# Pair hand-over in the message layers, wider step spacing and a longer row ring in the attention layers of a graph network kernel

**Trace summary.** The page is one execution under the profiler, slowest core; times in us unless marked ns, Lnnn a source line. Parts: engine busy times, 40 slices in busy tenths (PEclk is TensorE's granted clock), DMA queues, the critical chain, the costliest instruction groups (busy, mean ns, idle before and its releaser), DMA issues.

```text
span 7396.0 us, 116092 instructions
## 1 busy us (share of the span) xinstructions
PE 5574.0 (75%) x32977; PEld 4572.4 (62%) x32977; DVE 4508.1 (61%) x13873; ACT 2924.3 (40%) x12251; POOL 4743.0 (64%) x4869
## 2 busy tenths in 40 slices
PE   7988844888888887877867777747777765777774
PEld 6655513777775566766556666646666654667663
DVE  5443323666664577776446777765676765676766
ACT  2545313777773466666322222212222221222221
POOL 1777776777770477777037777717777744777770
PEclk9999999999995799999569889868888876888895
DMA  3111113444441344555024444424444433444441
GB/s 103 40 39 40 31 22 108 124 125 125 125 126 14 99 142 142 143 145 131 7 80 135 125 133 126 133 42 121 130 127 132 128 79 86 134 125 135 125 130 17
DMA packets 389513, 753.22 MB, mean 102 GB/s; under 512 B 101825, under 2 KB 248434, under 8 KB 388122
## 3 DMA queue, kind: packets, MB, share of 16 engines
q0 software_dynamic: 180928, 305.59, 18.9%
q1 hardware_dynamic: 203610, 425.90, 16.9%
q10 hardware_dynamic: 4352, 14.30, 0.7%
HBM read 639.02 MB, written 105.63 MB: 101 GB/s over the span
## 4 chain that ended last, share of the span: by engine, by line
POOL 32%; issue 12%; PE 8%; DVE 7%; DMA 6%; ACT 1%; DVEq 1%; POOLq 0%; SPq 0%; ACTq 0%
POOL AR L508 22%; POOL AR L500 9%; DMA AR<-gtab_d,AR 5%; PE PS L1131 2%; PE PS L1147 1%; DVE AR L1715 1%; PE PS L1144 1%; DMA AR<-ptab_d,AR 1%; DVE AR L1728 1%; DVE AR L1737 1%; PE PS L1004 0%; DMA gtab_d<-AR 0%; PE PS L1121 0%; ACT AR L877 0%; PE PS L1094 0%
## 5 line engine op out<-in xcount | busy, mean ns | idle before, releaser
L508 POOL DMA_INDIRECT AR<-gtab_d,AR x2436 | 2388.6, 981 | 1317.0 <-issue 701.3
L500 POOL DMA_INDIRECT AR<-ptab_d,AR x1624 | 1565.9, 964 | 768.4 <-issue 491.1
L1147 PE MATMUL PS<-AR,ident 128*128 128x132 f32 x4872 | 1150.7, 322 | 456.0 <-DMA AR<-gtab_d,AR 451.6
L1147 PEld LDWEIGHTS PS<-AR,ident 128*128 128x128 f32 x4872 | 856.9, 218 | 588.7 <-DMA AR<-gtab_d,AR 583.0
L1144 PE MATMUL PS<-AR 128*128 x4872 | 1087.3, 309 | 54.6 <-DMA AR<-ste_d 38.0
L876 ACT ACTIVATE AR<-PS 128x8 f32<-128x8 f32 x1218 | 222.4, 183 | 2057.2 <-PE PS L1147 2051.4
L485 POOL DMA_INDIRECT rec_d<-AR x782 | 778.5, 996 | 389.0 <-issue 236.9
L1131 PE MATMUL PS<-AR 128*112 128x132 f32 x4872 | 883.6, 323 | 162.2 <-DVE AR L1715 147.1
L1078 PE MATMUL PS<-AR,ident 128*128 128x160 f32 x3248 | 783.3, 323 | 283.4 <-DMA AR<-ptab_d,AR 277.7
L1715 DVE TENSOR_TENSOR AR<-AR,PS 112x132 f32 x2436 | 707.5, 290 | 426.2 <-DVE AR L1715 325.3
L1144 PEld LDWEIGHTS PS<-AR 128*128 128x128 f32 x4872 | 862.6, 220 | 81.6 <-issue 80.5
(11 more groups left out here) (323 smaller groups left out, 8401.7 us busy)
## 6 DMA issues: line engine op xcount, KB each, us to landing
AR<-ste_d SPq DMA_DIRECT2D x404, 512.0 KB
AR<-nbb_d SPq DMA_DIRECT2D x303, 224.0 KB
ste_d<-AR SPq DMA_DIRECT2D x101, 512.0 KB
AR<-gtab_d,AR POOLq DMA_INDIRECT x2436
AR<-ptab_d,AR POOLq DMA_INDIRECT x1624
nbb_d<-AR SPq DMA_DIRECT2D x101, 224.0 KB
AR<-key_d SPq DMA_DIRECT2D x94, 224.0 KB
rec_d<-AR POOLq DMA_INDIRECT x782, 2.2
```

The source lines that it names most:

```text
L500: e.indirect_dma_start(out=XJ1[:, t % 32, :], out_offset=None, in_=tabs_d[0][:, :], in_offset=off).then_inc(done_, 16)
L508: e.indirect_dma_start(out=xj2(t)[:, t % 4, :], out_offset=None, in_=tabs_d[1][:, :], in_offset=off).then_inc(done_, 16)
L1147: x = e.matmul(o, ident[:, :], xj2(t)[:, t % 4, :], start=False, stop=True, skip_group_check=True)
```

**Old kernel.**

| what | before |
|---|---|
| median of three runs | 7391.13 us |
| the profiled execution: its own time, its span | 7398.04 us, 7396.0 us |
| busy: TensorE, VectorE, ScalarE, GpSimd | 75%, 61%, 40%, 64% of the span |
| message gathers (L500): count, first and last start | 1624, 1204.8 and 3512.1 us |
| attention gathers (L508): count, first and last start | 2436, 3787.4 and 7217.3 us |
| mean of one gather's issue, L500 and L508 | 964 ns, 981 ns |
| granted TensorE clock, 3787 to 4840 us and 4840 to 4886 us | 0.87, 0.55 |

**Reference program.**

```python
def _block(h, src, dst, w, ...):                      # message layer, twice, D = 160
    ecat = concatenate([h[src], h[dst]], axis=-1)
    em = relu(_layernorm(ecat @ wm.T + bm, gm, bem)) * w[:, None]
    msum = segment_sum(em, dst)
    cnt = segment_sum(ones_like(w), dst)[:, None]
    messages = msum / (cnt + 1e-08) * (cnt > 0)
    ...                                               # update of h, node by node

def _gatv2_layer(x, src, dst, edge_e, ...):           # attention layer, three times, 4 heads of 32
    gl, gr = x @ Wl + bl, x @ Wr + br
    xj = gl[src]
    e = leaky_relu(xj + gr[dst] + edge_e, 0.2)
    alpha = einsum('ehc,hc->eh', e, att_w)
    alpha = exp(alpha - segment_max(alpha, dst)[dst])
    alpha = alpha / (segment_sum(alpha, dst)[dst] + 1e-16)
    return segment_sum(xj * alpha[..., None], dst) + bias
```

**Modification.** In the message layers sum, norm, scaling and scatter are handed over by pairs of tiles and no longer by fours; VectorE takes the adds of pair u-3 ahead of the scaling of pair u. In the attention layers a chunk's steps lie three rounds apart (lags 2, 5, 8, 11 and 12 instead of 1, 2, 3 and 4), the exponentials are copied from PSUM to SBUF, the product runs in round i+20 instead of i+13, the scatter in round i+23 instead of i+14, the add in round i+21 instead of i+14 and ahead of the product, the pairs of rows take four PSUM banks instead of three, and the ring of gathered rows holds 32 fours instead of 24. Masks and one-hots are loaded at matching places.

```diff
 # GpSimd, attention
-                        if t >= 96:
-                            w.wait_ge(s_px, quad_at(layer - 2, t // 4 - 24))
+                        if t >= 128:
+                            w.wait_ge(s_px, quad_at(layer - 2, t // 4 - 32))
 # TensorE, messages: rounds of fours, now by pairs within
-                    if 2 <= j:
-                        i = j - 2
-                        w.wait_ge(s_vt, quad_at(l, i))
...
+                    for u in (2 * j, 2 * j + 1):
+                        v_ = u - 4
+                        if 0 <= v_:
+                            w.wait_ge(s_vt, pair_at(l, v_))
...
 # VectorE, messages
-                    if 1 <= j <= NQ:
-                        i = j - 1
-                        w.wait_ge(s_rms, quad_at(l, i))
...
+                    for u in (2 * j, 2 * j + 1):
+                        v_ = u - 3
+                        if 0 <= v_ < 2 * NQ:
+                            w.wait_ge(s_scat, pair_at(l, v_))
...
+                        if 0 <= u < 2 * NQ:
+                            w.wait_ge(s_rms, pair_at(l, u))
...
 # TensorE, attention
-                for j in range(NQ + 14):
+                for j in range(NQ + 23):
                     def pair(u):
-                        if u >= 3:
-                            w.wait_ge(s_relu, pair_at(l, u - 3))
+                        if u >= 4:
+                            w.wait_ge(s_relu, pair_at(l, u - 4))
...
-                    if 14 <= j + 0 and j - 14 < NQ:
-                        scat(j - 14)
+                    if 23 <= j:
+                        scat(j - 23)
                     if j < NQ:
                         pair(2 * j)
                         pair(2 * j + 1)
 # ScalarE, attention
-                    if 13 <= j:
-                        i = j - 13
+                    if 20 <= j:
+                        i = j - 20
...
 # VectorE, attention
-                for j in range(NQ + 14):
-                    for lag, step in ((1, scans), (2, carries), (3, args)):
+                for j in range(NQ + 21):
+                    for lag, step in ((2, scans), (5, carries), (8, args)):
                         c = step_of(j, lag)
                         if c is not None:
                             step(c)
-                    if 13 <= j and j - 13 < NQ:
-                        i = j - 13
+                    if 21 <= j:
+                        add_quad(j - 21)
+                    if 20 <= j and j - 20 < NQ:
+                        i = j - 20
                         w.wait_ge(s_p, quad_at(l, i))
                         done(e.tensor_tensor(
                             PX[:, i % 3, :, :, 0:32], xj2(4 * i)[:, :, 0:128].rearrange("p k (h c) -> p k h c", h=4),
                             PX[:, i % 3, :, :, 32:33].to_broadcast([128, 4, 4, 32]), ALU.mult), s_px)
-                    if 14 <= j:
-                        add_quad(j - 14)
```

More of the change, by code:

```diff
@@ L155, in gnn_program @@
         ring0 = cur[0]
+        xq0 = cur[0]
         XJ = carve(32 * D)
@@ L158, in gnn_program @@
         NBB = carve(16 * B).bitcast(BF16).rearrange("p (g k n) -> p g k n", g=8, k=4)
+        XQ = AR[:, xq0:xq0 + 12 * 528]
+        SQ4 = AR[:, xq0 + 6400:xq0 + 8192].rearrange("p (g k n) -> p g k n", g=4, k=4)
         u0 = cur[0]
@@ L177, in gnn_program @@
         SF, SR, SS = carve(128), carve(128), carve(128)
-        PT = carve(2 * 128).rearrange("p (g n) -> p g n", g=2)
+        PT = carve(128)
+        PB = carve(2 * 128).rearrange("p (g n) -> p g n", g=2)
         CC = carve(2)
@@ L188, in gnn_program @@
         SRC = carve(T).bitcast(I32)
+        WDL = AR[:, cur[0]:cur[0] + 2 * T]
         W = carve(T)
@@ L498, in gpsimd_program @@
                         if t >= 32:
-                            w.wait_ge(s_sum, quad_at(layer, t // 4 - 8))
+                            w.wait_ge(s_sum, pair_at(layer, 2 * (t // 4 - 8) + 1))
                         e.indirect_dma_start(out=XJ1[:, t % 32, :], out_offset=None, in_=tabs_d[0][:, :],
@@ L641, in sync_program @@
                 e.dma_start(tabs_d[1].rearrange("(b p) f -> p b f", p=B), Z132).then_inc(s_tab, 16)
-                for g8 in range(NG + 5):
+                for g8 in range(NG + 9):
                     if l == 0 and g8 == 0:
@@ L649, in sync_program @@
                         read_ste(e, w, l + 2, g8)
-                    if g8 == 0 or g8 % 4 == 2 and g8 // 4 + 1 < NCH:
-                        load_masks(e, w, l, 0 if g8 == 0 else g8 // 4 + 1)
-                    o8 = g8 - 5
+                    if g8 < 2:
+                        load_masks(e, w, l, g8)
+                    elif g8 >= 13 and g8 % 4 == 1 and g8 // 4 - 1 < NCH:
+                        load_masks(e, w, l, g8 // 4 - 1)
+                    o8 = g8 - 9
                     if o8 >= 0:
@@ L823, in scalar_program @@
                                           KEY[:, 32 * c:32 * c + 32].unsqueeze(1).to_broadcast([128, 4, 32]), ACT.Copy), s_k4)
[L824 to L829, removed]
+                    for u in (2 * j, 2 * j + 1):
+                        if u < 0:
+                            continue
+                        w.wait_ge(s_sum, pair_at(l, u))
+                        if u >= 8:
+                            w.wait_ge(s_vt, pair_at(l, u - 8))
+                        for t in (2 * u, 2 * u + 1):
                             w.wait_own()
-                            done(e.activation(JK, PS[(t // 2) % 4][:, (t % 2) * D:(t % 2 + 1) * D], ACT.Square,
-                                              accum_out=SSQ[:, j % 4, kk:kk + 1]))
+                            done(e.activation(JK, PS[u % 4][:, (t % 2) * D:(t % 2 + 1) * D], ACT.Square,
+                                              accum_out=SSQ[:, u % 8, t % 2:t % 2 + 1]))
                         w.wait_own()
-                        done(e.activation(SSQ[:, j % 4, 4:8], SSQ[:, j % 4, 0:4], ACT.Sqrt, bias=eps[:, :], scale=1.0 / D), s_rms)
+                        done(e.activation(SSQ[:, u % 8, 2:4], SSQ[:, u % 8, 0:2], ACT.Sqrt, bias=eps[:, :], scale=1.0 / D), s_rms)
                 for b in range(-1, NB):
@@ L866, in scalar_program @@
                     turn_block(p, b, 0, b % 2, HT1, HT2, False)
-                for j in range(NQ + 14):
+                for j in range(NQ + 20):
                     def relu(u):
@@ L886, in scalar_program @@
                         done(e.activation(FR, FD, ACT.Exp), s_f)
-                    if 12 <= j and j - 12 < NQ:
-                        i = j - 12
-                        w.wait_ge(*nl_sem(l, i))
-                        if i >= 6:
-                            w.wait_ge(s_scat2, pair_at(l, 2 * (i - 6) + 1))
-                        done(e.activation(SQB[:, i % 6, :, 0:B], NBB[:, nb_slot(l, i), :, :], ACT.Copy), s_oh2)
-                    if 13 <= j:
-                        i = j - 13
[L895 to L903, removed]
+                    c = step_of(j, 12)
@@ new lines, in scalar_program @@
+                    if c is not None:
+                        w.wait_ge(s_r, chunk_at(l, c))
+                        done(e.activation(PB[:, c % 2, :], PS[4][:, 0:128], ACT.Copy), s_pb)
+                    if 20 <= j:
+                        i = j - 20
+                        w.wait_ge(*nl_sem(l, i))
+                        if i >= 4:
+                            w.wait_ge(s_scat2, pair_at(l, 2 * (i - 4) + 1))
+                        done(e.activation(SQ4[:, i % 4, :, :], NBB[:, nb_slot(l, i), :, :], ACT.Copy), s_oh2)
+                        c, t0 = i // 8, 4 * i % 32
+                        w.wait_ge(s_pb, chunk_at(l, c))
+                        if i >= 3:
+                            w.wait_ge(s_scat2, pair_at(l, 2 * (i - 3) + 1))
+                        done(e.activation(PX[:, i % 3, :, :, 32], PB[:, c % 2, :].rearrange(
+                            "p (h t) -> p t h", h=4)[:, t0:t0 + 4, :], ACT.Copy), s_p)
@@ L1053, in tensor_program @@
                         done(e.matmul(PS[6][:, 0:128], K4, ident[:, :], start=True, stop=True), s_kx)
-                    if 2 <= j:
-                        i = j - 2
-                        w.wait_ge(s_vt, quad_at(l, i))
-                        w.wait_ge(s_sw, quad_at(l, i))
-                        for v_ in (2 * i, 2 * i + 1):
+                    for u in (2 * j, 2 * j + 1):
+                        v_ = u - 4
+                        if 0 <= v_:
+                            w.wait_ge(s_vt, pair_at(l, v_))
+                            w.wait_ge(s_sw, quad_at(l, v_ // 2))
@@ L1059, in tensor_program @@
                             w.wait_ge(s_acc, pair_at(l, v_ - 2) if v_ >= 2 else 0)
                             for t in (2 * v_, 2 * v_ + 1):
-                                x = e.matmul(PS[4 + v_ % 2][0:B, (t % 2) * 161:(t % 2 + 1) * 161], SW[:, i % 4, t % 4, :],
-                                             VB[:, i % 3, t % 4, :], start=True, stop=True, skip_group_check=True)
```

(91 more changed lines are left out.)

33 lines of the change are left out of this document (16 added, 17 removed).

**Estimate beforehand.** GpSimd's gather issue was taken to bound the layers, leaving only the drain after each layer's last gather to change. 7391 + 102 (attention drains) - 6 (message layers) = 7487 us; predicted 7485 us, range 7435 to 7525.

**Outcome.** The kernel now needs 5.4% more time.

The changed kernel takes 7796.72 us (median of 8 runs, 7784.89 to 7819.16) against 7399.24 us before (8 runs): ratio 1.0537, 95% interval 1.0520 to 1.0554, or about 397 us more. The profiled execution after took 7796.35 us with a span of 7794.6 us.

What follows compares the result with a forecast made beforehand.

Steps and rivals of the forecast that it cites:

- the first one: Inside a layer GpSimd, a gather every 1.25 us, never waits over 0.3 us for TensorE; rings, order, hand-over sizes buy nothing.
- The drain: After an attention layer's last gather: 23 fours left instead of 15, 34 us more a layer, 102 us over three.
- The wait for TensorE's matmuls in each round: Attention drain: with adds ahead of the product, VectorE waits 0.97 us a round, within a 3.3 us round.
- the 8 fours more: Attention drain: VectorE trails by two rounds; 8 more fours at 3.3 us a round add 26 us a drain.
- the term that failed: Attention drain: product, matmul and adds of one four in series; rounds that now wait add about 8 us.
- The message layers: Last gather's matmul to last add, 8 us: pairs shorten this by about 3 us, 6 us in two layers.
- The strongest way to the other side: Gathers' mean issue falls from 981 to 944 ns, 90 us; drains cost only 60: 7355 us; over 0.2% faster: 0.08.

**Why the prediction was right about the side and wrong about the size.**

The kernel was forecast at 7485 us, 7435 to 7525, slower than before; it took 7797 us against 7399 us. Slower was right, and of the 397 us about a quarter had been forecast.

**The step that failed** is the first one: that GpSimd never waits long for another engine inside a layer, so that rings, order and hand-over there do not matter. The waits stayed as read (0.3 us at most after, too), but it read only the waits ahead of a gather and took the gather's own duration for a constant. The main cause of the outcome sits in that duration: the attention gathers' mean rose from 981 to 1092 ns, 272 us over 2436 gathers, with the median at 944 ns both times. VectorE's two multiplications of SBUF tensors each hold a gather in issue until 0.82 us after their end. The change put the adds ahead of the row product (rows times weights), so the row product stands directly in front of the logit product, and the window grew from 0.69 to 1.29 us: a gather that comes early in it takes 2.00 us. All 562 attention gathers over 0.98 us in the changed kernel end 0.81 to 0.83 us behind one of these multiplications, 559 of them behind the second. Two runs show the cause by taking the adjacency away. With the changed kernel's product put back ahead of the adds, all lags kept, the mean fell to 991 ns and the kernel to 7478 us. With a reduction of 0.55 us put between the two multiplications it fell to 1012 ns and 7635 us, although VectorE did 333 us more work. Two runs that put multiplications next to each other in the kernel before did not make such a window: with the logit product directly ahead of the row product 14 of 14 gathers held by the first were let through before the second, and with an additional multiplication behind the row product 136 of 144 (mean 1000 ns, 7459 us). Why row product and logit product join in the order of the changed kernel, and those pairs do not, stays open. The trace before had the clue: a mean 37 ns over the median and gathers up to 1549 ns. The prediction used that excess only as something the change might remove; what caused it, and whether the change made more of it, was not looked up.

The Trainium skill, SBUF — State Buffer, section Who interferes with whom, says that a VectorE instruction with two SBUF inputs contends with a GpSimd instruction that reads SBUF. The trace agrees, with 2.00 us for a gather that starts in the first of the two multiplications; that it is the reading of the row numbers in SBUF that is held, no run here shows. The same section of the Trainium skill infers that such an operation leaves the generation of a DMA's descriptors alone. The runs show the issue of an indirect DMA held as a whole, and not which part of it, so they do not decide this. The same section of the Trainium skill also says that a reduction never contends on this chip; the trace agrees, since the reduction of 0.55 us let all 362 gathers through that the row product had held.

**The drain: mechanism right, size off.** Forecast was that VectorE would have 23 fours left after a layer's last gather instead of 15, at 3.3 us a round, 34 us more in each of three layers. There were 23, but a round without a chunk's steps took 4.05 us, and a drain (from the last gather's matmul to the last add) grew by 52 us, about 155 us in all instead of 102. The wait for TensorE's matmuls in each round, taken as 0.97 us from one round before, was 1.44 and 2.07 us in turn, at a granted clock of 0.53. With the product ahead of the adds the drain took 76 us instead of 99. So the longer lags cost 28 us, near the 26 us forecast for the 8 fours more, and the term that failed is the serial order of product, matmul and adds: 24 us where 8 us had been put. Why the wait alternates was not tested.

**The message layers: side right, size and place wrong.** Forecast were 6 us less from shorter layer ends, 3 us a layer. With the message part alone the kernel took 7370 us against 7397, 28 us less; the ends gave 2 us a layer, and 23 us came from the gathers' issue, 964 to 950 ns. In the trace of the first message layer, 95 of the 110 gathers over 0.98 us before start under VectorE's four one-hot comparisons (L1481), and the 173 gathers under that line have a mean of 1028 ns. After, 106 gathers start under the same line (now L1487), with a mean of 961 ns. That the comparisons hold them is read from the trace and was not tested by itself.

**The strongest way to the other side**, that the wider spacing would bring the gathers' mean down to the median, ran the other way. The spacing itself is near neutral on the gathers: with spacing, lags and ring as changed and the old order of product and adds the mean was 991 ns, against 981 ns, or 25 us. What the lags leave beside it is the longer drain, about 28 us in each of three layers.

**What to carry to other kernels.**

When an engine issues back to back and bounds a stage, look at the spread of its own durations, not only at its waits: here a mean above the median was another engine's doing, and the timeline named it by what the long ones overlap. Where GpSimd issues gathers, be wary of two VectorE operations with two SBUF operands next to each other; in this kernel adds that read PSUM, or a reduction, between them let the gathers through. Not every such pair held as one, so look in the trace where the long gathers end. And the lag added to this pipeline was paid again in the drain of each layer: 8 fours more cost 28 us there in each of three layers.

**What the runs showed of the hardware that was not expected.**

A multiplication of two SBUF tensors on VectorE (128x512, 0.69 us) holds the issue of an indirect DMA on GpSimd: the held gather ends 0.82 us behind it and takes up to 1.55 us instead of 0.94 us in the kernel before, or 2.2 us where two multiplications held as one. Of three such pairs back to back, one held as one (286 of 289 gathers caught by its first ended behind its second), the two others let the gathers through between them (14 of 14 and 136 of 144). Adds with one PSUM operand did not hold gathers (in the changed kernel 252 that met an add with another add behind it took at most 0.96 us), and a reduction did not either. One more instruction on VectorE, a reduction of 0.55 us in each of 609 rounds, made a kernel 162 us faster.
